# Weaving the statistics of the next tile into the apply pass of a layer norm, and moving one load to another queue

### What does this kernel compute?

```python
x = _layernorm(x + attn(x, ...))     # over the 4096 features, eps 1e-5
x = _layernorm(x + ffn(x, ...))
# inside attn, at its end:
yn = (yg * lax.rsqrt(var + EPS)).reshape(B, L, I) * norm_weight
yn = yn * jax.nn.silu(gate)          # the gating loop
out = jnp.einsum('bli,di->bld', yn, out_proj_w)
```

### What does the change do?

In the gating loop the gate load is issued from ScalarE's queue. In the layer norm the body is cut into `stats_icc`, `rows` and `apply_icc`; the statistics of tile 0 run alone, and then each chunk of the apply pass of a tile is followed by the same chunk of the statistics pass of the next tile. The operations of each part are as before. Since PSE and PSF now hold sums while `ffn_head` runs, that function uses PSG.

```diff
     for ic in range(32):
         s4 = ic % 4
         gt, yt = gtile[s4], ytile[s4]
-        p.dma(f"gg{s4}", gt[:, 0:L], gate_sp[ic * 128:(ic + 1) * 128, :], q="sync")
+        p.dma(f"gg{s4}", gt[:, 0:L], gate_sp[ic * 128:(ic + 1) * 128, :], q="act")
...
     def ln_phase(x_dram, add_dram, out_f32_dram, out_bf, tagc, after_tile=None):
-        for it in range(NT2):
+        def stats_icc(it, icc):
             t1 = it * TT2
...
+            s4 = icc % 4
+            q = "pool" if icc % 4 == 3 else "dve"
+            xs, as_, xr = xstg[s4], astg[s4], xres4[s4]
+            p.dma(f"lx{s4}", xs[:, 0:TT2], x_dram[icc * 128:(icc + 1) * 128, t1:t1 + TT2])
+            p.dma(f"la{s4}", as_[:, 0:TT2],
+                  add_dram[icc * 128:(icc + 1) * 128, t1:t1 + TT2])
+            p.tt(q, xr[:, 0:TT2], xs[:, 0:TT2], as_[:, 0:TT2], ALU.add)
+            p.copy(q, xrbf[s4][:, 0:TT2], xr[:, 0:TT2])
+            p.mm(PSE, onescolb, xrbf[s4][:, 0:TT2], start=(icc == 0), stop=(icc == 31),
+                 psum_ap=PSE.handle[0:1, 0:TT2])
+            p.act("act", as_[:, 0:TT2], xr[:, 0:TT2], AF.Square)
+            p.mm(PSF, onescolb, as_[:, 0:TT2], start=(icc == 0), stop=(icc == 31),
+                 psum_ap=PSF.handle[0:1, 0:TT2])
+
+        def rows(it):
...
+        def apply_icc(it, icc):
+            t1 = it * TT2
+            s4 = icc % 4
+            q = "pool" if icc % 4 == 3 else "dve"
+            xs, as_, xr = xstg[s4], astg[s4], xres4[s4]
+            xrb = xresB[icc % 2]
+            p.dma(f"lx{s4}", xs[:, 0:TT2], x_dram[icc * 128:(icc + 1) * 128, t1:t1 + TT2])
+            p.dma(f"la{s4}", as_[:, 0:TT2],
+                  add_dram[icc * 128:(icc + 1) * 128, t1:t1 + TT2])
+            p.tt(q, xr[:, 0:TT2], xs[:, 0:TT2], as_[:, 0:TT2], ALU.add)
+            p.tt(q, xrb[:, 0:TT2], xr[:, 0:TT2], mrep[:, 0:TT2], ALU.subtract)
+            p.tt(q, xr[:, 0:TT2], xrb[:, 0:TT2], rrep[:, 0:TT2], ALU.mult)
...
+                p.dma(f"{tagc}{s4}", out_bf[icc * 128:(icc + 1) * 128, t1:t1 + TT2],
+                      xr[:, 0:TT2], q="act")
+
+        for icc in range(32):
+            stats_icc(0, icc)
+        for it in range(NT2):
+            rows(it)
             for icc in range(32):
...
+                apply_icc(it, icc)
+                if it + 1 < NT2:
+                    stats_icc(it + 1, icc)
             if after_tile is not None:
-                after_tile(it, t1)
+                after_tile(it, it * TT2)
...
-        p.mm_group(PSE, [(astT[:, dc * 32:(dc + 1) * 32],
+        p.mm_group(PSG, [(astT[:, dc * 32:(dc + 1) * 32],
```

More of the change, by code:

```diff
@@ L809, in ln_phase @@
             p.copy("dve", rrep[:, 0:TT2], PSG[:, 0:TT2])
-            for icc in range(32):
[L811 to L828, removed]
@@ new lines, in apply_icc @@
+        def apply_icc(it, icc):
[10 more added lines that the diff above has]
+            p.tt(q, xr[:, 0:TT2], xrb[:, 0:TT2], rrep[:, 0:TT2], ALU.mult)
+            if out_f32_dram is not None:
+                p.dma(f"lo{s4}", out_f32_dram[icc * 128:(icc + 1) * 128, t1:t1 + TT2],
+                      xr[:, 0:TT2], q="act")
+                p.copy("act", out_bf[:, icc * 2048 + t1: icc * 2048 + t1 + TT2],
+                       xr[:, 0:TT2])
+            else:
+                p.dma(f"{tagc}{s4}", out_bf[icc * 128:(icc + 1) * 128, t1:t1 + TT2],
+                      xr[:, 0:TT2], q="act")
@@ L855, in ffn_head @@
         TTl = TT2
-        p.mm_group(PSE, [(astT[:, dc * 32:(dc + 1) * 32],
+        p.mm_group(PSG, [(astT[:, dc * 32:(dc + 1) * 32],
                           h1b[:, dc * 2048 + t1: dc * 2048 + t1 + TTl], None, None)
                          for dc in range(32)],
-                   psum_ap=PSE.handle[0:32, 0:TTl])
-        p.copy("act", zb[:, t1:t1 + TTl], PSE[0:32, 0:TTl])
+                   psum_ap=PSG.handle[0:32, 0:TTl])
+        p.copy("act", zb[:, t1:t1 + TTl], PSG[0:32, 0:TTl])
         for tts in range(t1 // 128, (t1 + TTl) // 128):
-            p.mm_group(PSF, [(h1b[:, dc * 2048 + tts * 128: dc * 2048 + tts * 128 + 128],
+            p.mm_group(PSG, [(h1b[:, dc * 2048 + tts * 128: dc * 2048 + tts * 128 + 128],
                               wgb[:, dc * 4:(dc + 1) * 4], None, None) for dc in range(32)],
-                       psum_ap=PSF.handle[0:128, 0:4])
-            p.tt("dve", lgt, PSF[:, 0:4], eb_rep, ALU.add)
+                       psum_ap=PSG.handle[0:128, 0:4])
+            p.tt("dve", lgt, PSG[:, 0:4], eb_rep, ALU.add)
             p.reduce("dve", lgm, lgt, ALU.max)
```

### What did one profiled run look like?

One profiled execution on the slowest core, in us unless ns is written; L12 is line 12 of the kernel. 1 busy time (PEld: TensorE's weight loads), 2 busy tenths in 40 slices (PEclk: granted clock), 3 DMA queues, 4 the chain that ended last, 5 costly groups with the idle time before them and its releaser, 6 DMA issues.

```text
span 8963.9 us, 82625 instructions; the slowest of 8 cores (8890.3 to 8963.9 us)
## 1 busy us (share of the span) xinstructions
PE 5337.5 (60%) x26536; PEld 2529.4 (28%) x26536; DVE 2982.8 (33%) x5470; ACT 1194.9 (13%) x2594; POOL 1739.7 (19%) x1653
## 2 busy tenths in 40 slices
PE   3999999999962322232222241999943359999321
PEld 2444444444421222122222230444411023333100
DVE  1111111111136555555555541111145541111566
ACT  0000000000002333333333323000012210000110
POOL 1000000000002333333333354000012210000233
PEclk9999999999985555555555555999965579999655
DMA  6222222222210000000000007222256742222678
GB/s 206 85 84 86 90 83 84 91 84 83 86 61 15 24 5 19 24 5 19 5 24 19 5 13 172 83 84 92 84 154 184 192 141 76 82 82 82 177 212 216
DMA packets 449493, 765.31 MB, mean 85 GB/s; under 512 B 114824, under 2 KB 303368, under 8 KB 405896
## 3 DMA queue, kind: packets, MB, share of 16 engines
q1 hardware_dynamic: 326952, 600.59, 22.7%
q10 hardware_dynamic: 122112, 159.44, 5.2%
HBM read 583.72 MB, written 159.38 MB: 83 GB/s over the span
## 4 chain that ended last, share of the span: by engine, by line
PE 49%; DVE 19%; DMA 8%; POOL 8%; issue 8%; ACT 5%; SPq 2%; DVEq 1%; ACTq 0%; POOLq 0%
PE PS L189 48%; DVE AR L233 10%; POOL AR L209 7%; DVE AR L209 5%; ACT AR L252 3%; DVE AR L259 3%; DMA out_fm<-AR 2%; DVE AR L223 2%; DMA h1f_sp<-AR 2%; ACT L252 2%; PE PS L197 2%; SPq L740 1%; DMA AR<-attn_sp 1%; DMA AR<-ffn_sp 1%; DMA AR<-xt 1%
## 5 line engine op out<-in xcount | busy, mean ns | idle before, releaser
L189 PE MATMUL PS<-AR 128*128 128x512 bf16 (+3 forms) x23808 | 4701.1, 364 | 1270.9 <-DVE AR L259 467.1
L189 PEld LDWEIGHTS PS<-AR 128*128 128x128 bf16 (+1 forms) x23808 | 2287.1, 106 | 3689.5 <-issue 1619.3
L209 POOL TENSOR_TENSOR AR<-AR 128x512 f32<-128x512 f32 (+4 forms) x1040 | 1260.5, 1218 | 2517.3 <-ACT AR L258 1313.6
L259 DVE CAST AR<-PS 128x512 bf16<-128x512 f32 x576 | 398.5, 692 | 3933.3 <-PE PS L189 3933.3
L197 PE MATMUL PS<-AR 128*128 128x64 bf16 (+7 forms) x2072 | 578.5, 401 | 1570.3 <-DVE AR L209 814.9
L233 DVE SCALAR_TENSOR_TENSOR AR<-AR 128x256 f32<-128x256 bf16 (+1 forms) x2560 | 1092.6, 460 | 526.4 <-ACT AR L252 375.4
L259 POOL CAST AR<-AR 128x512 bf16<-128x512 f32 (+1 forms) x352 | 426.6, 1212 | 4231.3 <-DMA AR<-win_t 2289.4
L252 ACT ACTIVATE AR<-AR 128x512 bf16<-128x512 f32 (+5 forms) x1417 | 691.6, 497 | 3885.5 <-DVE AR L209 2389.0
L209 DVE TENSOR_TENSOR AR<-AR 128x512 f32<-128x512 f32 (+7 forms) x944 | 710.4, 763 | 529.3 <-ACT AR L252 126.3
L252 ACT ACT_TABLE_LOAD x229 | 293.8, 1283 | 3267.0 <-DVE AR L233 3157.6
L197 PEld LDWEIGHTS PS<-AR 128*128 128x128 bf16 (+4 forms) x2072 | 187.9, 125 | 1910.2 <-issue 1887.5
(11 more groups left out here) (12 smaller groups left out, 89.7 us busy)
## 6 DMA issues: line engine op xcount, KB each, us to landing
AR<-win_t SPq DMA_DIRECT2D x161, 1024.0 KB, 8.5
AR<-wout_t SPq DMA_DIRECT2D x64, 1024.0 KB, 6.0
AR<-xt SPq DMA_DIRECT2D x256, 256.0 KB, 4.7
AR<-wup_t SPq DMA_DIRECT2D x64, 1024.0 KB, 6.7
AR<-h1f_sp SPq DMA_DIRECT2D x256, 256.0 KB, 5.1
AR<-xt SPq DMA_DIRECT2D x32, 1024.0 KB, 10.8
AR<-attn_sp SPq DMA_DIRECT2D x256, 128.0 KB, 4.6
h1f_sp<-AR ACTq DMA_DIRECT2D x128, 256.0 KB, 6.1
```

The source lines that it names most:

```text
L189: inst = e.matmul(pap, la, ra, start=(i == 0), stop=(i == n - 1))
L209: return self._record(q, lambda e: e.tensor_tensor(oap, aap, bap, op), [a, b], [out])
L259: return self._record(q, lambda e: e.tensor_copy(oap, aap), [a], [out])
```

### How long did it take before?

| what | before |
|---|---|
| runs | 8917.49 and 9288.12 us, median 9102.8 us |
| profiled execution | 8965.46 us |
| span in the profile, slowest core (core 1) | 8963.9 us |
| spans of the 8 cores | 8890.3 to 8963.9 us |
| mean granted TensorE clock, cores 0 to 3 and 4 to 7 | 0.752 and 0.754 |
| busy: TensorE, VectorE, ScalarE, GpSimd | 60%, 33%, 13%, 19% |
| HBM read, written | 583.72 MB, 159.38 MB |

### Faster or slower?

The kernel now needs 8.4% more time.

The changed kernel is slower: 9960.48 us median of 11 runs (9663.69 to 10242.49) against 8974.92 us of 10 runs (8917.49 to 9309.28) before, and the ratio is 1.0838, 95% interval 1.0787 to 1.0889. The layer norms and the gating loop of the profile can be compared, since TensorE does not set their pace.

The account below looks back on a forecast made before the run. The prediction took waits for a shared buffer slot to bound the woven layer norms, which stream data. From about 8940 us, +450 us there and +30 us in the gating loop gave 9420 us, range 9130 to 9700.

Parts of the forecast that it names:

- the sign: Whole kernel: slower by over 2% was given a chance of 0.86, within 2% 0.10, faster by over 2% 0.04.
- a ring of four slots becomes one slot deep: Layer norms: apply and statistics take the same slot one right behind the other, so the four slots act as one.
- waits for the store of the apply chunk: Layer norms: the statistics add must wait until the apply chunk's store has landed, 2.4 to 5.4 us, holding up VectorE.
- a surcharge of 2.5 us at GpSimd's pair: Layer norms: one pair in four runs on GpSimd, its load queued in SyncE's order; 2.5 us added per group.
- a group of four chunks at 28 us: Layer norms: VectorE pairs plus the addition for GpSimd's pair cost 28 us a group, 224 us per 32-chunk tile.
- three pairs on VectorE of 8.5 us: Layer norms: each VectorE pair of apply and statistics, with store and issue, takes 6.8 to 9.8 us, taken as 8.5.
- 11 us of row block: Layer norms: the row block brings a woven tile from 224 us to about 235.
- a woven tile of 235 us: Layer norms: a woven tile with its row block takes about 235 us instead of 160, 75 us more.
- +450 us: Both layer norms: six woven tiles at 75 us more each add 450 us.
- the 8940 us from which the prediction started: Whole kernel before the change: about 8940 us in undisturbed executions, the base to which the forecast added its terms.
- +30 us: Gating loop: load and Silu follow each other, 2.4 to 5.4 plus 1.91 us against 4.15; +30 us over 32 steps.
- The way to the other side: Layer norms: stores land fast and weaving hides six row blocks of some 20 us without slot waits; kernel then 8820 us.

### Why was the prediction right about the sign and too small in size?

The main cause of the measured outcome is that the woven passes (each chunk of one tile's apply pass followed by the same chunk of the next tile's statistics) put two uses of one buffer slot next to each other, so that each chunk waited in full for its own slot: the three tiles between the first and fourth row block of the second layer norm took 806 us instead of 471, and with the statistics moved two slots further on, and nothing else changed, 525 us; in both layer norms together 543 of the 688 us lost came back. In the second layer norm the rest was still waiting for slots: with four buffers of their own for its statistics its three tiles took 403 us. In the first layer norm 92 of 353 us stayed with the slots apart, and what they are was not tested.

**The mechanism.** The prediction said that a ring of four slots becomes one slot deep, and that VectorE, working in order, waits for the store of the apply chunk before each statistics add. The profile shows it: VectorE's adds in the second layer norm waited 350 us for stores instead of 73, while their own time stayed (832 and 850 ns). The DMA share over the three tiles fell from 0.81 to 0.45.

**The wait that it left out.** The prediction hung the price on the store and counted the load only as a surcharge of 2.5 us at GpSimd's pair. But the load of the statistics waits on the same slot, in SyncE's queue, and holds the next apply load behind it. With the sum of the statistics kept in the load buffer, so that no add waits for a store, the kernel still took 9527.52 us, with 434 us of load wait in the place of 348 us of store wait; with only the loads moved to another slot, its spans were 9589 us against 9649. Both waits had to go. This did not change the sign, but whoever had mended the store alone would have got some 150 us of 750 back.

The Trainium skill says on its page "DMA: Bandwidth & Descriptors" (section "Anatomy of one DMA — SWDGE (gpsimd) path") that the DMA engines themselves do not wait on semaphores: any semaphore wait is on the sequencer that issues, before dispatch. The trace agrees, for loads that SyncE issues: with the statistics moved two slots further on, a small load went out at 8748.65, when the matmul that held its buffer (8747.55, 1.01 us) was done, and the loads behind it went out after it.

**The size: the step that failed.** The prediction priced a group of four chunks at 28 us: three pairs on VectorE of 8.5 us, and 2.5 us for GpSimd's pair, whose load stands in the same queue. With 11 us of row block that makes a woven tile of 235 us, 75 us more than before, and six of them +450 us. This price failed, above all in its surcharge for the loads. Over the three woven passes of the second layer norm, the step from one statistics add on VectorE to the next took 8.8 us on average, near the 8.5; past GpSimd's chunk it took 14.1 us, which is 5.3 us more and not 2.5. There VectorE waited for loads that stood in SyncE's queue until GpSimd had read its buffer. A woven pass of 32 chunks took 247 us (9285.72 to 9533.09), 30.9 a group, and the row block left 17 to 21 us bare, not 11: 264 to 278 us a tile in the second layer norm, against 157, so +112. In the first layer norm a woven tile took 295 us against 177, +118; the low-rank head after each tile stands in the chain of both kernels. Six tiles make +688, not +450. By the ratio, the 8940 us from which the prediction started become some 9690, not 9420.

**The gating loop: the size came right by luck.** The prediction had +30 us, since the gate load and the Silu would follow each other in ScalarE's stream, 2.4 to 5.4 and 1.91 us a step. The loop from the scan's last store to the first store after it went from 170.4 to 198.2 us, and the kernel with that load alone moved had spans of 8932 against 8900 us. But a step is not that sum: the next load went out 0.07 us after the Silu started and ran under it, so that 5.40 us from Silu to Silu are one landing of a load and its issue. Before the change a step was of the same kind, 4.65 us, since SyncE's queue, occupied for 3.6 us by each transposing load, let the next gate load out about when the one before landed. So some 23 of the 28 us are longer steps, in which the loads landed 5.2 us after their issue on average instead of 4.5; why they landed later is open. The rest is the first load, which used to go out 70 us before the scan's last store and now goes out behind it.

The page "DMA: Bandwidth & Descriptors" of the Trainium skill says (section "Issuing engines are not separate DMA queues") that starting transfers from several engines only saves issue time. The trace agrees: the DMA engines were busy 95% of this loop before and 90% after, and no time was won.

**The way to the other side.** The prediction named it: six row blocks of some 20 us hidden, if no slot wait comes. With four buffers of their own for the statistics, the second layer norm showed three tiles at 134 us instead of 157, 68 us in all, but not for that reason. In the woven order, too, a row block stands between two passes: it left VectorE bare for 12.7 to 14.7 us, against 13.9 to 15.5 before the change. The gain is that VectorE's adds waited 76 us instead of 142, with twice as many slots. The waits for shared slots cost far more (806 against 403 us for the same three tiles).

Two things were not tried: own buffers in the first layer norm, where the memory is not idle, and eight slots without weaving.

### What carries over to other kernels?

When two passes over the same ring of buffers are woven together, count the uses between one use of a slot and the next, not the number of slots: four slots used as 0, 0, 1, 1 are one deep, used as 0, 2, 1, 3, 2, 0 they are at least three deep, and one changed index gave back 543 us here. A slot has several holders (the load, the sum until its store has landed, the buffer that a matmul reads last), and taking one wait away may only uncover the next of the same length, so look for what stands behind the longest wait before mending it. A load that moves into a compute engine's own queue goes out only when that engine comes to it: here the first gate load went out behind the scan's last store and no longer 70 us before it, and never were two gate loads under way at once. How far ahead loads really run is read from their issue and landing times, not from the number of slots: the gating loop had four slots and mostly one gate load under way before the change.

### What did the runs show of the hardware that was not expected?

The kernel with the fastest second layer norm, the one with four own buffers for its statistics, has the slowest transfers there. The DMA view of the three tiles, before and then with own buffers (KB each, median us from issue to landing), and the windows view of the latter:

```profile
AR<-h1f_sp SPq DMA_DIRECT2D x192, 256.0 KB, 5.3
...
out_fm<-AR ACTq DMA_DIRECT2D x96, 256.0 KB, 6.4
```

```profile
AR<-h1f_sp SPq DMA_DIRECT2D x188, 256.0 KB, 9.6
out_fm<-AR ACTq DMA_DIRECT2D x96, 256.0 KB, 7.7
```

```profile
8747.40:9150.30 402.90, 108.72 (x204) 18.53 (x204) 297.22 (x385) 62.10 (x99) 150.31 (x121) 0.50 0.87 249
```

A load lands in 9.6 us instead of 5.3, a store in 7.7 instead of 6.4, and yet the rate is 249 GB/s against 214, with a DMA share of 0.87 against 0.81: more transfers are under way at once, 8.6 loads on average over the three tiles instead of 4.4 (the sum of their times from issue to landing, over the stretch). In the slow kernel the loads landed in 4.2 us at 127 GB/s, with 2.0 of them under way. A short landing time was here a sign that too little was in flight.
